# Attention scores from a stacked copy of q and k: matmuls of 64 rows beside matmuls of 32

### What is the reference?

```python
x = _ln(src) * (1.0 + scale) + shift
q = (x @ Wq + bq).reshape(B, S, N_HEAD, HEAD_DIM).transpose(0, 2, 1, 3)   # 16 heads of 32
k = (x @ Wk + bk).reshape(B, S, N_HEAD, HEAD_DIM).transpose(0, 2, 1, 3)
v = (x @ Wv + bv).reshape(B, S, N_HEAD, HEAD_DIM).transpose(0, 2, 1, 3)
scores = jnp.einsum('bhqd,bhkd->bhqk', q / math.sqrt(HEAD_DIM), k)
scores = scores + attention_bias                       # 4 x 16 x 1024 x 1024, f32
scores = jnp.where(src_mask, -jnp.inf, scores.astype(jnp.float32))
probs = jax.nn.softmax(scores, axis=-1).astype(v.dtype)
ctx = jnp.einsum('bhqk,bhkd->bhqd', probs, v)
x = x + (ctx @ Wo + bo)
h = _ln(x) * g2 + beta2
ff = _gelu2(h @ W1 + b1) @ W2 + b2
out = rotate(x + ff)
```

### What was edited?

For each head group, SyncE copies the high part of q and both parts of k, head by head, into two new pairs of tiles. In `qq` a head has 64 rows: its high q twice. In `kk` it has 64 rows: its high k and its low k. A matmul of these 64 rows gives the sum of two of the three products of a head. In the turns 3 to 7 of the eight of a head group the scores are four such matmuls, two heads to a tile, and then four matmuls of 32 rows for low q by high k, as before. Turns 0 to 2 are left as they were. The copies of k are issued in turn 0 (32 partitions of 4 KB each, 8 transfers), those of q in turn 1 (32 partitions of 2 KB, 8 transfers), ahead of that turn's bias loads. A scratch area for dynamic transfers is set to 1 KB.

```diff
+    qq = [new(f"qq{i}", [P, OWN], F32R) for i in range(2)]
+    kk = [new(f"kk{i}", [P, S], F32R) for i in range(2)]
...
+    STACK_FROM, STACK_LOADS = 3, 4 * GH
...
+            def stack_keys(a):
+                sp.wait_ge(proj_lo, PROJ * (a + 1))
+                sp.wait_ge(qk_done, 2 * NT * a)
+                for j in range(GH):
+                    for part in range(2):
+                        at = (2 * (j % 2) + part) * DH
+                        sp.dma_start(kk[j // 2][at:at + DH, :].bitcast(F32), kp[a % 2][part][j * DH:(j + 1) * DH, :].bitcast(F32)).then_inc(stacked, 16)
+
+            def stack_queries(a):
+                for j in range(GH):
+                    for copy in range(2):
+                        at = (2 * (j % 2) + copy) * DH
+                        sp.dma_start(qq[j // 2][at:at + DH, :].bitcast(F32), qp[a % 2][0][j * DH:(j + 1) * DH, :].bitcast(F32)).then_inc(stacked, 16)
...
             for g in range(HALVES):
                 w = turned_unit(g)
+                if g % (2 * NT) == 0:
+                    stack_keys(g // (2 * NT))
+                if g % (2 * NT) == 1:
+                    stack_queries(g // (2 * NT))
...
                 qcols, kcols = slice(t * P, (t + 1) * P), slice(half * CH, (half + 1) * CH)
+                if g % (2 * NT) >= STACK_FROM:
+                    if g % (2 * NT) == STACK_FROM:
+                        pe.wait_ge(stacked, 16 * STACK_LOADS * (a + 1))
+                    for j in range(GH):
+                        rows = slice(2 * (j % 2) * DH, 2 * (j % 2 + 1) * DH)
+                        pe.matmul(ps_s[j][:], qq[j // 2][rows, qcols], kk[j // 2][rows, kcols], start=True, stop=False)
+                    for j in range(GH):
+                        rows = slice(j * DH, (j + 1) * DH)
+                        mm = pe.matmul(ps_s[j][:], qp[a % 2][1][rows, qcols], kp[a % 2][0][rows, kcols], start=False, stop=True)
+                    mm.then_inc(qk_done, 1)
+                    return
                 for n, (x, y) in enumerate(SPLIT):
...
-    nc = bacc.Bacc("TRN2", target_bir_lowering=False, num_devices=CORES)
+    nc = bacc.Bacc("TRN2", target_bir_lowering=False, num_devices=CORES, dynamic_dma_scratch_size=KB)
```

More of the change, by code:

```diff
@@ L167, in build_program @@
     x_loaded = [sem(f"x_loaded{i}") for i in range(NK // 2)]
-    wqk_loaded, rows_loaded = (sem(n) for n in ("wqk_loaded", "rows_loaded"))
+    wqk_loaded, rows_loaded, stacked = (sem(n) for n in ("wqk_loaded", "rows_loaded", "stacked"))
     wo_loaded = [sem(f"wo_loaded{kt}") for kt in range(KT)]
```

### What did one profiled run look like?

One profiled execution on the slowest core, in us unless ns is written; L12 is line 12 of the kernel. 1 busy time (PEld: TensorE's weight loads), 2 busy tenths in 40 slices (PEclk: granted clock), 3 DMA queues, 4 the chain that ended last, 5 costly groups with the idle time before them and its releaser, 6 DMA issues.

```text
span 327.7 us, 7472 instructions; the slowest of 8 cores (325.8 to 327.7 us)
## 1 busy us (share of the span) xinstructions
PE 311.5 (95%) x2858; PEld 245.8 (75%) x2858; DVE 222.3 (68%) x549; ACT 217.1 (66%) x400; POOL 166.3 (51%) x107
## 2 busy tenths in 40 slices
PE   7899999999999999999989988899999999999993
PEld 7767877667777777777767767678998888888872
DVE  3859566677767877678778877854745656665566
ACT  3447884589778898788788999696355354534410
POOL 1000699997998789998887996024001110000000
PEclk9999999999999999999999999999999999999999
DMA  7999950485666877666669994504001423120003
GB/s 168 340 316 351 335 194 0 130 257 192 196 193 193 263 226 218 197 197 203 216 217 244 289 253 147 171 3 130 2 0 64 131 64 128 66 64 0 1 2 128
DMA packets 15300, 53.20 MB, mean 162 GB/s; under 512 B 1824, under 2 KB 1824, under 8 KB 15136
## 3 DMA queue, kind: packets, MB, share of 16 engines
q1 hardware_dynamic: 15264, 52.72, 51.6%
HBM read 51.67 MB, written 1.05 MB: 161 GB/s over the span
## 4 chain that ended last, share of the span: by engine, by line
PE 76%; DVE 7%; ACT 7%; issue 5%; DMA 4%; POOL 1%; DVEq 0%; SPq 0%; ACTq 0%
PE ps_pT L469 14%; PE ps_s L648 11%; PE ps_ctx L496 7%; PE ps_x L413 7%; PE ps_s L457 7%; PE ps_pT L639 6%; PE ps_x L639 3%; ACT row L1105 3%; PE ps_ctx L639 3%; PE ps_x L520 3%; PE ps_x L423 3%; PE ps_pT L423 2%; DMA xin<-in_x 2%; DMA row<-in_bias 2%; PE ps_ctx L423 2%
## 5 line engine op out<-in xcount | busy, mean ns | idle before, releaser
L373 POOL TENSOR_TENSOR row<-row,maskneg 128x1024 f32<-128x1024 f32 x64 | 136.1, 2148 | 46.1 <-ACT maskneg L1038 33.8
L1105 ACT ACTIVATE row<-row,negmax 128x1024 f32<-128x1024 f32 x64 | 73.7, 1152 | 3.4 <-DVE negmax L854 2.7
L469 PE MATMUL ps_pT<-ident,row 128*128 128x128 f32 x512 | 70.9, 279 | 1.5 <-ACT probT L684 0.9
L469 PEld LDWEIGHTS ps_pT<-ident,row 128*128 128x128 f32 x512 | 55.2, 140 | 16.0 <-issue 13.3
L684 ACT COPY probT<-ps_pT 128x512 f32<-128x512 f32 x80 | 45.1, 584 | 20.4 <-PE ps_pT L469 19.2
L854 DVE CUSTOM_DVE_ANT_0 row<-ps_s,row,half_max 128x512 f32<-128x512 f32 x64 | 45.0, 742 | 11.4 <-PE ps_s L457 11.4
L648 PE MATMUL ps_s<-w_part,u 128*128 128x512 f32 x192 | 46.2, 391 | 0.3 <-DVE u L985 0.2
L850 DVE CUSTOM_DVE_ANT_0 row<-ps_s,row 128x512 f32<-128x512 f32 x64 | 41.4, 686 | 7.4 <-PE ps_s L457 7.4
L648 PEld LDWEIGHTS ps_s<-w_part,u 128*128 128x128 f32 x192 | 35.8, 188 | 8.3 <-DVE u L985 1.0
L496 PE MATMUL ps_ctx<-probT,vst 128*32 128x128 f32 x1024 | 34.4, 275 | 2.7 <-ACT rbT L1121 2.4
L684 DVE COPY probT<-ps_pT 128x512 f32<-128x512 f32 x48 | 32.9, 686 | 1.4 <-PE ps_pT L469 1.4
(11 more groups left out here) (159 smaller groups left out, 412.7 us busy)
## 6 DMA issues: line engine op xcount, KB each, us to landing
row<-in_bias SPq DMA_DIRECT2D x64, 512.0 KB, 4.8
w_raw<-in_W SPq DMA_DIRECT2D x16, 512.0 KB, 3.4
xin<-in_x SPq DMA_DIRECT2D x4, 512.0 KB, 12.9
ada<-in_W_ada SPq DMA_DIRECT2D x4, 512.0 KB, 12.3
wqk_raw<-in_wqk SPq DMA_DIRECT2D x4, 512.0 KB, 8.1
wv_raw<-in_Wv SPq DMA_DIRECT2D x1, 1024.0 KB, 16.2
wo_raw<-in_Wo SPq DMA_DIRECT2D x4, 256.0 KB, 5.8
out<-out_sb SPq DMA_DIRECT2D x4, 256.0 KB, 2.0
```

The costliest lines, as they stand in the source:

```text
L373: pool.tensor_tensor(row[s % RING][:], row[s % RING][:], maskneg[:, un % NT, :], ALU.add).then_inc(mask_added, 1)
L469: tr = pe.transpose(ps_pT[half][:, m * P:(m + 1) * P], row[s % RING][:, kt * P:(kt + 1) * P], ident[:])
L1105: act.activation(row[s % RING][:], row[s % RING][:], ACT.Exp, scale=-1.0, bias=negmax[:, s:s + 1], accum_out=rowsum[:, un % 2, j:j + 1]).t ...
```

### How fast was the old version?

| what | value |
|---|---|
| time, median of 3 runs | 330.38 us (329.32 to 331.42) |
| profiled execution, time | 329.6 us |
| profiled execution, span of the slowest core | 327.7 us (all cores 325.8 to 327.7) |
| TensorE matmul busy | 311.5 us, 95% of the span |
| VectorE busy | 222.3 us, 68% |
| ScalarE busy | 217.1 us, 66% |
| GpSimd busy | 166.3 us, 51% |
| transfers | 53.20 MB, mean 162 GB/s |
| score matmuls | 384, first and last start 45.9 and 207.4 us |

### What happened to the run time?

Change in run time: +3.0%.

The changed kernel takes 339.91 us (median of 4 runs, 339.0 to 342.44) against 330.23 us before: a ratio of 1.0305, with a 95% interval of 1.0261 to 1.035. That is 9.7 us slower. The profiled execution took 339.47 us, its slowest core (core 4) 337.7 us.

A forecast was written before the change was run, and what follows sets the result against it. The prediction took TensorE to set the pace: 0.14 us saved on each of 20 half units, 2.8 us at most, half put through (1.4 us), with copies mostly hidden, gave 329.0 us, range 326.5 to 332.5.

The forecast's parts named there:

- the sum has no term for TensorE's wait for the copies: Score blocks: 0.14 us saved on each of 20 half units, 2.8 us at most; half put through, 1.4 us.
- the ring of 13 rows should mostly hide this: GpSimd's bias rows: a buffer of 13 rows was to mostly hide delays from copies queued ahead of them.
- the way to 336 us: Copies hold bias rows, 1 to 2 us per group reach the scores, plus costly row-group turns; slower by over 1%: 0.12.
- 39.5 us for a head group: Time a head group takes, against GpSimd's 34 us for 16 bias rows and some 4 us of other work.
- about 5 us a group: Each burst of copies into the queues: some 5 us of transfers at 200 to 300 GB/s, 1.5 MB per head group.
- 0.14 us shorter was forecast: A half unit's score block on TensorE was to take 0.76 us in place of 0.90.
- the turn from 64 rows to 32: Inside a score block, narrow matmuls may wait for the wide ones, one of which lasts 0.39 us.
- the term for the rounds: Score block on TensorE: two wide rounds at 0.23 us each and a narrow one at 0.30, 0.76 us in all.
- ScalarE swallows part: From 165 to 205 us, with TensorE busy only 18.1 to 18.6 of 20 us, ScalarE would swallow part of the saving.

### Why was the prediction wrong?

The forecast was no measurable change, 329.0 us in a range of 326.5 to 332.5; the kernel took 339.91 us against 330.23, 9.7 us more.

- **The main cause: the copies that build the stacked tiles.** With all 64 copies made and the score matmuls left as they were, the kernel took 340.06 us against 330.39: the whole loss. With the new matmuls and the copies of the first head group alone it took 331.67. The largest piece falls in the last head group: its turns 24 to 31 took 40.7 us instead of 34.9 in the changed kernel, and 35.3 when its sixteen copies alone were left out. That kernel took 335.46 us against 330.13, so 4.4 of the 9.7 us came back; of the 5.3 that stayed, 3.4 are lost before turn 24 (1.9 of them also with the copies of the first head group alone), and the rest isn't settled.
- **The step that failed first: the sum has no term for TensorE's wait for the copies.** The forecast let them land in time. In the changed kernel SyncE issued the last head group's sixteen copies from 173.07 to 185.60 us, TensorE was ready for turn 27 at 185.85, and the last copy of q landed 7.79 us after its issue. TensorE stood 7.08 us on the slowest core, 2.7 to 7.1 us on the eight. After it the granted clock was 0.83 over the 20 us window, some 6.8 us at 1.2 GHz, and eight transposes took 1.97 us instead of 1.09. This wait and the slower turn behind it make up the last group's loss: 8.5 us instead of 4.2 from turn 26 to 27, 5.9 instead of 4.5 from 27 to 28.
- **The step that failed beside it: "the ring of 13 rows should mostly hide this".** The forecast named this mechanism, bias rows held back and GpSimd without room to catch up, but only as the way to 336 us, with a chance of 0.12, and took the share of a whole head group for its size. Its 39.5 us for a head group is in the trace 41.1 and 40.6 us for the middle groups, where a projection stands beside the scores and a turn takes some 5 us. In the last group there is none and most turns take 4.2 to 4.6, while SyncE also loads Wo, 256 KB in each of four turns, and GpSimd also has Wo and the context to split. That is where the sum should have been made. With TensorE's wait for the copies moved four turns back, so that no core waited for a copy, the kernel still took 339.27 us: a bias row issued right behind the copies of k at 176.28 could be masked only at 187.22, after 7.13 us of idle time of GpSimd, one behind the copies of q landed 10.06 us after its issue, and GpSimd's late work held the output projection for 4.83 us. The two waits cover each other: taking TensorE's away alone brought only 0.8 us (340.06 to 339.27).
- **What was left out of the sum: the time to issue a transfer.** The forecast priced the copies by bytes, about 5 us a group. SyncE needs about 0.6 us for each, one after another, with the bias rows in the same queue: sixteen took 10.9 us. The same number with a sixth of the bytes still cost 4.2 us (334.58 us against 330.39), the same bytes in four transfers 3.6 us (333.69 us against 330.13), the sixteen full ones 9.7. So number and bytes each have a price, and together they cost more than the sum of the two runs (4.2 + 3.6 = 7.8). Which weighs more isn't shown, nor what it counts that each of the sixteen has 32 partitions and each of the four 128.
- **The block of scores: 0.14 us shorter was forecast, it is 0.20 us longer.** Right was that eight matmuls stream as many rounds of 512 columns as twelve, three (four matmuls of 32 rows run at once, or two of 64). The forecast said that the turn from 64 rows to 32 might cost, and gave it no time. Wrong was the term for the rounds, 0.23 + 0.23 + 0.30 = 0.76 us; the block takes 1.10. The forecast read 0.90 us as three rounds of 0.30. The trace fits better as rounds of 0.233 us, the spacing of the full matmuls beside them (four in 0.93 us), and 0.20 us each time the number of rows of a matmul changes: 3 x 0.233 + 0.20 = 0.90 before; 2 x 0.233 + 0.20 = 0.67 for the wide part (measured 0.66 to 0.67) and 0.233 + 0.20 = 0.43 for the narrow part (measured 0.43). The new block pays the 0.20 twice. The fit is by three measured lengths with two unknowns; no run took the change of rows away alone, so it is an estimate. By the Trainium skill, page TensorEngine Tiling (Array Packing), section Tiling Modes, changing the tiling mode drains TensorE; the trace is in line with it, with about 0.20 us for each change.
- **What that block costs in the end was small.** 20 x 0.20 is 4 us, and the kernel with the new blocks and few copies was 1.3 us slower (ratio 1.0043, 1.0018 to 1.0067). Nine of the 20 changed turns didn't grow. In some of them a wait of TensorE for ScalarE took the 0.2 us in: in turn 28 it was 0.45 us long before and 0.26 after. That ScalarE swallows part was right, though it was part of a loss and not of a gain.

### What carries over to other kernels?

Matmuls of 32 rows that already run four at once gained nothing here from being packed two to a matmul: count rounds of columns, not instructions, and look for time at each change of the number of rows inside a block. Price a transfer by its turn in the issuing queue as well as by its bytes, and look at what stands behind it in that queue. Compare the time from the first issue to the last landing with the time until the first use. Make the sum in the shortest stretch that repeats the pattern, here the last head group, and not in the average one.

### What did the runs show of the hardware?

- A block of four matmuls of 64 rows and four of 32 takes 1.10 us, one of twelve of 32 rows 0.90. In the kernel with the copies of the first group alone this holds for all 20 changed blocks of all eight cores (0.66 to 0.67 us and 0.43 to 0.44 us for the two parts).
- Issuing a copy between tiles took SyncE 0.59 us (median), whether it moved 16 or 128 KB. By the Trainium skill, page DMA: Bandwidth & Descriptors, section Issuing engines are not separate DMA queues, the sequencer's time to start a transfer is usually small beside the transfer itself. For one copy the trace agrees: 0.59 us beside 5.3 us from issue to landing (median, 64 KB). For eight in a row it doesn't help: they took 5.91 us to issue, with the bias rows behind them.
- After an idle time of 7.08 us TensorE came back at a lower granted clock: the four matmuls of 64 rows took 1.22 us and not 0.73. In the kernel before, where TensorE's waits in turns 24 to 31 are up to 0.5 us on that core, the granted clock of this stretch is 1.00.
